# Products of the head weights on TensorE: two heads interleaved in the two halves of the array rows, in place of one head after the other

## The chip, the cores and the metric

The kernel runs on all 8 cores of one Trainium2 chip. Each core works on its own 256 of 2048 tokens and reads what it needs of the rest from memory; no core waits for another. The time of a run is that of its slowest core, in microseconds (us). On a core, TensorE (matmuls and transposes), VectorE (DVE), ScalarE (ACT) and GpSimd (POOL) each work through a list of instructions of their own in order; SyncE (SP) issues most of the loads. They wait for each other only through semaphores.

## The reference

One block over x of shape 2048 x 128: a layer norm, attention with 16 heads of width 64 and a bias by relative position (T5 buckets), gated by the SiLU of a mixture of 8 experts of which each token takes two, plus the residual:

```
xn = layernorm(x)
s  = softmax(q k^T + position_bias) v, joined over heads, @ Wo      q, k, v = xn @ Wq, Wk, Wv
h_e = relu(xn @ W1[e] + b1[e]);  f = sum over the top 2 experts e of gate_e * (h_e @ W2[e] + b2[e])
out = x + s * silu(f)
```

## The kernel before

The kernel never forms q, k or v. For each head it multiplies the weights: A = Wq Wk^T (128 x 128, over the 64 columns of the head), and B = Wv Wo likewise. The scores of a head are then (xq A) x^T, and its output (P x) B. Sixteen heads are eight pairs; the weights of a pair lie in the 128 partitions, the even head's in partitions 0 to 63 and the odd head's in 64 to 127.

The program has two parts. In the **setup** every engine goes through a written list of small jobs (`TENSOR_ORDER`, `SCALAR_ORDER`, `VECTOR_ORDER`, `POOL_ORDER`, and `LOAD_ORDER` for SP's queue). Then comes the **main loop** of 64 steps (eight pairs of heads by eight blocks of 256 tokens), in which TensorE makes scores, the value products and the maxima of the next pair. The jobs of the setup that matter here:

- `a.0` to `a.3` (line 368) and `b.0` to `b.3` (line 379): the products A and B. Job i makes four heads, those of one parity of half i // 2 of the pairs: four matmuls of 64 rows by 128 columns into one PSUM bank. a.0 and b.0 use the lower 64 partitions, a.1 and b.1 the upper, and so on. In the trace each such matmul is two instructions, so a job is "x8", with the tile names WQ,WK or WV,WO.
- ScalarE saves the bank: `a` to Ah (line 591, shown as PH), `b` to B (line 596). For `a`, VectorE then takes the remainder, `a_low` (line 754, shown as PL).
- `x.c`: four transposes of normalised tokens (line 403). ScalarE saves them (xTh, line 605), VectorE the remainder, `x_low` (xTl, line 764). `norm.c` (line 747) normalises four tiles of tokens on VectorE and is needed by x.c.
- `q.p`: the queries of pair p, six matmuls (lines 338 to 340 with PH, PL); saved by ScalarE (Qh, line 601) and VectorE, `q_low` (Ql, line 759).
- `up.e`: the first layer of expert e, twelve matmuls into ST (lines 338 to 340 with W1h, W1l); `down.e`: its second layer, eight matmuls (line 434). `w.e` (line 612) is ScalarE's rounding of W1 of expert e after its load, `w_low.e` (line 304) GpSimd's remainder. `hidden.e` (line 623) is the ReLU.
- `m.i`: the scores of one chunk for the maxima of the first pair (line 442), read by VectorE's `m_max.i`.
- On GpSimd, `v.0` (lines 297 and 299) subtracts a column from WV and precedes b.0.

The small jobs u, xq, a, q, x, b, m, gt and turn share three banks (SM0, SM1, MV) in turn, by their place in `TENSOR_ORDER`: `bank_of` takes the index modulo 3, and `small_bank` makes TensorE wait until the job three places earlier has been read (for an `a` its a_low, for an `x` its x_low, for a `q` its q_low, for a `b` ScalarE's save, for an `m` its m_max).

Of the kernel before, what the change touches and what calls it, by code (L numbers as in the profile page):

```python
# [20 lines left out]
S, D = 2048, 128  # L21
H, DK = 16, 64
# [45 lines left out]
def jobs(text):  # L68

    return [(job.split(".")[0], int(job.split(".")[1])) for job in text.split()]  # L70
# [10 lines left out]


TENSOR_ORDER = jobs(
# [3 lines left out]
SCALAR_ORDER = jobs(  # L87
    "own.0 xq.0 w.0 u.0 a.0 w.1 hidden.0 u.1 stats.1 exp.0 hidden.1 a.1 a.2 x.0 w.2 a.3 w.3 x.1 q.0 x.2 b.0 x.3 "
    "hidden.2 b.1 hidden.3 q.1 w.4 w.5 gt.0 hidden.4 q.2 w.6 xh.0 hidden.5 q.3 xh.1 w.7 xh.2 b.2 hidden.6 q.4 b.3 "
    "q.5 q.6 hidden.7 xh.3 q.7")  # L90
VECTOR_ORDER = jobs(
# [27 lines left out]
def build(nc, x, x_own_d, wqT, wkT, wvT, wo, emb, wr, br, w1, b1, w2, b2, diffs, far_rows, ident_c, out):  # L119
    vec = nc.dram_tensor("bias_by_distance", [H, VEC], F32, kind="Internal").ap()  # L120
    with ExitStack() as ctx:
# [12 lines left out]
        bank_of = lambda *job: SMALL_BANKS[SMALL.index(job) % 3]  # L134


        xe, x_own, xq = t_("xe", [P, NT, D]), t_("x_own", [P, QT, D]), t_("xq", [P, QT, D])
        xqT, xqTh, xqTl = t_("xqT", [P, NQ]), t_("xqTh", [P, NQ], F32R), t_("xqTl", [P, NQ], F32R)
        xh, xl = t_("xh", [P, NT, D], F32R), t_("xl", [P, NT, D], F32R)
# [4 lines left out]
        WQ, WK, WV, WO = (t_(n, [P, NPAIR, D]) for n in ("WQ", "WK", "WV", "WO"))  # L144
# [33 lines left out]
        q_in, k_in, vo_in, route_in, br_in, b1_in, b2_in = (s_(n) for n in ("q_in", "k_in", "vo_in", "route_in", "br_in", "b1_in", "b2_in"))  # L178
# [7 lines left out]
        b_col, wk_ready, wv_ready, xparts, xh_ready = s_("b_col"), s_("wk_ready"), s_("wv_ready"), s_("xparts"), s_("xh_ready")  # L186
        u_ready, u_saved = s_("u_ready"), s_("u_saved")
        a_ready, ah_saved, al_saved, xqh_saved, xql_saved, b_ready, b_saved = s_("a_ready"), s_("ah_saved"), s_("al_saved"), s_("xqh_saved"), s_("xql_saved"), s_("b_ready"), s_("b_saved")
# [27 lines left out]
        with nc.Block() as block:  # L216
# [109 lines left out]
            def _(pe):  # L326
                def small_bank(job):

                    k = SMALL.index(job)
                    if k >= 3:  # L330
                        kind, i = SMALL[k - 3]
                        pe.wait_ge({"u": u_saved, "xq": xql_saved, "a": al_saved, "q": ql_saved, "x": xTl_saved, "b": b_saved,
                                    "m": mx_done, "gt": gT_saved, "turn": row_ready}[kind], i + 1)
                    return bank_of(*job)
# [14 lines left out]
                def own_tokens():  # L349
# [5 lines left out]
                        last = nc.tensor.transpose(bank[:, t * P:(t + 1) * P], xq[:, t, :], ident[:, :])  # L355
                    last.then_inc(xqT_ready, 1)

                def queries_by_keys(i):


                    if i % 2 == 0:
                        pe.wait_ge(wk_ready, i // 2 + 1)
                        pe.wait_ge(q_in, 16)
                    bank = small_bank(("a", i))
                    rows = slice(i % 2 * DK, i % 2 * DK + DK)
                    for j in range(4):
                        p = i // 2 * 4 + j
                        last = nc.tensor.matmul(bank[:, j * D:(j + 1) * D], WQ[rows, p, :], WK[rows, p, :], start=True, stop=True)
                    last.then_inc(a_ready, 1)

                def values_by_output(i):

                    if i == 0:
                        pe.wait_ge(wv_ready, 1)
                    bank = small_bank(("b", i))
                    rows = slice(i % 2 * DK, i % 2 * DK + DK)
                    for j in range(4):
                        p = i // 2 * 4 + j
                        last = nc.tensor.matmul(bank[:, j * D:(j + 1) * D], WV[rows, p, :], WO[rows, p, :], start=True, stop=True)  # L379
                    last.then_inc(b_ready, 1)  # L380

                def route():
                    pe.wait_ge(route_in, 16)
# [91 lines left out]
                def second_bias():  # L475
# [4 lines left out]
                    for t in range(QT):  # L480
                        last = nc.tensor.matmul(CT[:, t * D:(t + 1) * D], gT[:, t * P:(t + 1) * P], b2_s[:, :], start=True, stop=True)
                    last.then_inc(y_ready, 1)

                setup = {"u": bias_by_distance, "xq": lambda i: own_tokens(), "a": queries_by_keys, "b": values_by_output,
                         "route": lambda i: route(), "q": queries, "x": tokens, "up": up, "down": down, "m": first_maxima,
                         "gt": lambda i: turn_gates(), "bias2": lambda i: second_bias(), "turn": turn}
# [532 lines left out]
```

## Time and profile before

| | |
|---|---|
| median of 3 runs | 297.66 us (297.14 to 298.28) |
| span of the profiled execution, slowest core (core 6) | 297.4 us |
| spans of its eight cores | 290.7 to 297.4 us |
| TensorE busy, matmuls | 279.1 us, 94% of the span |
| ScalarE, VectorE, GpSimd busy | 63%, 62%, 58% |
| TensorE's share of the chain that ended last | 87% (DMA 6%) |

The page gives the profiled execution by its span alone; the span lies 0.26 us below the median of the runs. A span runs from a core's first to its last instruction. "Chain" is the sequence of work that ended last, followed back from the end. TensorE's rows are PE (matmul) and PEld (weight load).

### The profile page before, as it was taken

How to read it: one execution, taken by the hardware profiler on the slowest of the kernel's cores; microseconds unless marked ns; L12 is line 12 of the kernel's file. 1: busy time of each engine (PE TensorE's matmuls, PEld its weight loads, DVE VectorE, ACT ScalarE, POOL GpSimd, SP SyncE). 2: the span in 40 equal slices, each digit the busy share in tenths (PEclk: the TensorE clock that was granted, in tenths of full speed). 3: DMA queues.
4: the chain of work that ended last, by engine and by line, in shares of the span. 5: the costliest groups of instructions: out<-in, count | busy, mean ns of one | idle time of the engine just before them, and what ended most of it. 6: DMA issues, size and time to landing. Idle time of an engine off the chain costs nothing.

```text
span 297.4 us, 4085 instructions; the slowest of 8 cores (290.7 to 297.4 us)
## 1 busy us (share of the span) xinstructions
PE 279.1 (94%) x1360; PEld 227.2 (76%) x1360; DVE 185.4 (62%) x449; ACT 186.1 (63%) x339; POOL 172.4 (58%) x143
## 2 busy tenths in 40 slices
PE   0898799999899999999999999999999999999992
PEld 0577698999677888788878887888888788877871
DVE  3385747756777567457846774675568366735673
ACT  1383336645687686667558766866675687669750
POOL 0414103431498596769667866967696767665430
PEclk9999669999999999999999999999999999999998
DMA  6968953110020020002001100300000000000000
GB/s 144 272 150 173 247 128 109 35 35 2 11 70 0 0 78 3 0 1 78 2 0 37 42 2 0 78 3 0 0 0 2 0 0 0 3 1 1 2 0 18
DMA packets 12917, 12.85 MB, mean 43 GB/s; under 512 B 5416, under 2 KB 10288, under 8 KB 12896
## 3 DMA queue, kind: packets, MB, share of 16 engines
q1 hardware_dynamic: 12704, 12.52, 16.6%
q8 instruction: 11, 0.18, 0.3%
q10 hardware_dynamic: 192, 0.07, 0.1%
q14 instruction: 10, 0.08, 0.1%
HBM read 12.38 MB, written 0.20 MB: 42 GB/s over the span
## 4 chain that ended last, share of the span: by engine, by line
PE 87%; DMA 6%; DVE 2%; ACT 2%; SPq 1%; issue 1%; POOL 0%; ACTq 0%
PE CT L520 10%; PE CT L521 10%; PE CT L522 10%; PE ST L501 10%; PE ST L503 10%; PE ST L502 10%; PE SM L442 9%; DMA W<-in_w 6%; PE CT L434 4%; PE MV L534 2%; PE ST L338 2%; PE ST L339 1%; PE ST L340 1%; PE MV L465 1%; PE SM L379 1%; PE MV L379 1%
## 5 line engine op out<-in xcount | busy, mean ns | idle before, releaser
L322 POOL TENSOR_TENSOR PL<-PR,PH 128x512 fp32r<-128x512 f32 x120 | 152.4, 1295 | 64.0 <-ACT PH L678 64.0
L669 ACT ACTIVATE PR<-ST,far 128x512 f32<-128x512 f32 x128 | 81.2, 687 | 64.8 <-PE ST L503 42.4
L835 DVE TENSOR_REDUCE mx<-SM 128x2 f32<-128x512 f32 x123 | 83.0, 688 | 14.6 <-PE SM L442 12.3
L678 ACT ACTIVATE PH<-PR 128x512 fp32r<-128x512 f32 x128 | 74.5, 632 | 0.0
L501 PE MATMUL ST<-Qh,xTh 128*128 128x512 f32 x128 | 52.0, 406 | 0.9 <-ACT PR L669 0.8
L520 PE MATMUL CT<-PH,xh 128*128 128x512 f32 x128 | 51.4, 401 | 0.0
L521 PE MATMUL CT<-PL,xh 128*128 128x512 f32 x128 | 50.8, 397 | 0.0
L502 PE MATMUL ST<-Ql,xTh 128*128 128x512 f32 x128 | 50.6, 395 | 0.0
L503 PE MATMUL ST<-Qh,xTl 128*128 128x512 f32 x128 | 50.6, 395 | 0.0
L522 PE MATMUL CT<-PH,xl 128*128 128x512 f32 x128 | 50.5, 395 | 0.0
L442 PE MATMUL SM<-xTh,Qh 128*128 128x512 f32 x123 | 48.7, 397 | 0.0
L501 PEld LDWEIGHTS ST<-Qh,xTh 128*128 128x128 f32 x128 | 24.1, 188 | 6.8 <-ACT PR L669 1.7
L520 PEld LDWEIGHTS CT<-PH,xh 128*128 128x128 f32 x128 | 24.0, 188 | 6.3 <-ACT ctx_s L652 0.4
L522 PEld LDWEIGHTS CT<-PH,xl 128*128 128x128 f32 x128 | 24.1, 188 | 5.8
L503 PEld LDWEIGHTS ST<-Qh,xTl 128*128 128x128 f32 x128 | 24.1, 188 | 5.7
L521 PEld LDWEIGHTS CT<-PL,xh 128*128 128x128 f32 x128 | 24.1, 188 | 5.2
L502 PEld LDWEIGHTS ST<-Ql,xTh 128*128 128x128 f32 x128 | 24.1, 188 | 5.1
L442 PEld LDWEIGHTS SM<-xTh,Qh 128*128 128x128 f32 x123 | 23.2, 189 | 5.9 <-DVE mx L835 0.4
L304 POOL TENSOR_TENSOR W1l<-W,W1h 128x512 fp32r<-128x512 f32 x8 | 10.1, 1271 | 27.5 <-ACT W1h L612 27.5
L869 DVE TENSOR_TENSOR ST<-ST,tab 128x512 f32<-128x512 f32 (+1 forms) x16 | 9.7, 655 | 17.1 <-PE ST L503 17.1
L824 DVE TENSOR_TENSOR SM<-SM,tab 128x218 f32<-128x218 f32 (+1 forms) x31 | 12.6, 407 | 8.3 <-PE SM L442 8.3
L623 ACT ACTIVATE hT<-ST,b_s 128x256 f32<-128x256 f32 x32 | 12.7, 475 | 8.1 <-PE CT L434 4.7
(137 smaller groups left out, 306.3 us busy)
## 6 DMA issues: line engine op xcount, KB each, us to landing
W<-in_w SPq DMA_DIRECT2D x16, 256.0 KB, 6.9
tab<-bias_by_distance SPq DMA_DIRECT2D x8, 384.0 KB, 3.2
edge<-bias_by_distance SPq DMA_DIRECT2D x16, 90.0 KB, 3.2
xe<-in_x SPq DMA_DIRECT2D x2, 512.0 KB, 8.7
WK<-in_wkT SPq DMA_DIRECT2D x1, 512.0 KB, 6.4
WQ<-in_wqT SPq DMA_DIRECT2D x1, 512.0 KB, 7.9
WV<-in_wvT SPq DMA_DIRECT2D x1, 512.0 KB, 5.2
WO<-in_wo SPq DMA_DIRECT2D x1, 512.0 KB, 6.8
```

Of the source, the lines that this page charges most:

```text
L322: nc.gpsimd.tensor_tensor(PL[:, n % RS, :, h, :], PR[:, n % RP, :, h, :], raw(PH[:, n % RS, :, h, :]), ALU.subtract).then_inc(lo_done, 1)
L442: nc.tensor.matmul(bank[:, :], Qh[:, g, q0:q0 + P], xTh[:, c * CH:(c + 1) * CH], start=True, stop=True).then_inc(sm_ready, 1)
L501: nc.tensor.matmul(bank, xTh[:, k], Qh[:, g, :], start=True, stop=False)
L502: nc.tensor.matmul(bank, xTh[:, k], Ql[:, g, :], start=False, stop=False)
L503: last = nc.tensor.matmul(bank, xTl[:, k], Qh[:, g, :], start=False, stop=True)
L520: nc.tensor.matmul(CT[:, :], xh[:, t, :], hi, start=t == 0, stop=False)
L521: nc.tensor.matmul(CT[:, :], xh[:, t, :], lo, start=False, stop=False)
L522: last = nc.tensor.matmul(CT[:, :], xl[:, t, :], hi, start=False, stop=t == NT - 1)
L623: nc.scalar.activation(hT[:, e % 2, j, :], ST[e % 2][:, j * NQ:(j + 1) * NQ], ACT.Relu, bias=b1_s[:, e, j:j + 1]).then_inc(h_ready, 1)
L669: nc.scalar.activation(PR[:, n % RP, :, h, :], src[:, :, h, :], ACT.Exp, bias=far[:, s, 2 * g + h:2 * g + h + 1]).then_inc(exp_done, 1)
L678: nc.scalar.activation(PH[:, n % RS, :, h, :], PR[:, n % RP, :, h, :], ACT.Copy).then_inc(hi_done, 1)
L835: nc.vector.reduce_max(mx[:, h, t, 2 * c:2 * c + 2], bank[:, :].rearrange("p (s k) -> p s k", s=2), AX).then_inc(mx_done, 1)
```

## The change

`queries_by_keys` and `values_by_output` do nothing for odd i. For even i they wait for the banks of jobs i and i + 1, and then `both_heads` issues the eight matmuls of the two jobs alternately: head of the lower half into one bank, head of the upper half into the other. The semaphore of each job is still raised by its own fourth matmul. The order lists move each odd job next to its even one, which also moves its save on ScalarE and its a_low on VectorE.

```diff
-                def queries_by_keys(i):
-                    if i % 2 == 0:
-                        pe.wait_ge(wk_ready, i // 2 + 1)
-                        pe.wait_ge(q_in, 16)
-                    bank = small_bank(("a", i))
-                    rows = slice(i % 2 * DK, i % 2 * DK + DK)
+                def both_heads(i, first, second, done):
+                    banks = [bank_of(done[0], i), bank_of(done[0], i + 1)]
                     for j in range(4):
                         p = i // 2 * 4 + j
-                        last = nc.tensor.matmul(bank[:, j * D:(j + 1) * D], WQ[rows, p, :], WK[rows, p, :], start=True, stop=True)
-                    last.then_inc(a_ready, 1)
+                        for h in range(2):
+                            rows = slice(h * DK, h * DK + DK)
+                            last = nc.tensor.matmul(banks[h][:, j * D:(j + 1) * D], first[rows, p, :], second[rows, p, :],
+                                                    start=True, stop=True)
+                            if j == 3:
+                                last.then_inc(done[1], 1)
+                def queries_by_keys(i):
+                    if i % 2:
+                        return
+                    pe.wait_ge(wk_ready, i // 2 + 1)
+                    pe.wait_ge(q_in, 16)
+                    small_bank(("a", i))
+                    small_bank(("a", i + 1))
+                    both_heads(i, WQ, WK, ("a", a_ready))
...
 VECTOR_ORDER = jobs(
-    "own.0 xq.0 stats.0 a_low.0 stats.1 shift.0 scale.0 norm.0 norm.1 a_low.1 a_low.2 x_low.0 norm.2 a_low.3 "
+    "own.0 xq.0 stats.0 a_low.0 a_low.1 stats.1 shift.0 scale.0 norm.0 norm.1 x_low.0 a_low.2 a_low.3 norm.2 "
```

`values_by_output` is changed in the same way with WV, WO and `("b", b_ready)`. Its b.1 moves from behind x.3 to b.0, and b.3 from behind down.5 to b.2.

**TensorE, from x.2 to m.0 of the setup, before** (names: tile written <- tiles read; ident,xe is a transpose of tokens, WO,WV a `b` job, ST an `up`; in brackets the semaphores that are waited for):

```order
L403 MATMUL SM<-ident,xe 128x128 [waits al_saved,xe_ready]
L403 MATMUL SM<-ident,xe 128x128 x3
L379 MATMUL MV<-WO,WV 128x128 [waits xTl_saved,wv_ready]
L379 MATMUL MV<-WO,WV 128x128 x3
L338 MATMUL ST<-xqTh,W1h 128x256 [waits h_ready,w1_split]
...
L403 MATMUL SM<-ident,xe 128x128 [waits ql_saved,xe_ready]
L403 MATMUL SM<-ident,xe 128x128 x3
L379 MATMUL SM<-WO,WV 128x128 [waits xTl_saved]
L379 MATMUL SM<-WO,WV 128x128 x3
L442 MATMUL MV<-xTh,Qh 128x512 [waits b_saved,qh_saved,xTh_saved]
```

The same place after:

```order
L411 MATMUL SM<-ident,xe 128x128 [waits al_saved,xe_ready]
L411 MATMUL SM<-ident,xe 128x128 x3
L365 MATMUL MV<-WO,WV 128x128 [waits ql_saved,xTl_saved,wv_ready]
L365 MATMUL SM<-WO,WV 128x128
L365 MATMUL MV<-WO,WV 128x128
...
L338 MATMUL ST<-xqTh,W1h 128x256 [waits h_ready,w1_split]
...
L411 MATMUL SM<-ident,xe 128x128 [waits xTl_saved,xe_ready]
L411 MATMUL SM<-ident,xe 128x128 x3
L450 MATMUL MV<-xTh,Qh 128x512 [waits b_saved,qh_saved,xTh_saved]
```

The wait for q_low.0 (ql_saved) stood at x.3, behind up.2; it now stands at b.0, ahead of up.2. The second `b` group ahead of m.0 is gone.

**TensorE at the second half of the heads, before** (down.4, b.2, m.12, and further on down.5, b.3, m.15, q.5):

```order
L434 MATMUL CT<-W,hT 128x128 x4
L379 MATMUL SM<-WO,WV 128x128 [waits ql_saved]
L379 MATMUL SM<-WO,WV 128x128 x3
L442 MATMUL SM<-xTh,Qh 128x512 [waits mx_done,xTh_saved]
...
L434 MATMUL CT<-W,hT 128x128 x4
L379 MATMUL MV<-WO,WV 128x128 [waits mx_done]
L379 MATMUL MV<-WO,WV 128x128 x3
L442 MATMUL SM<-xTh,Qh 128x512 [waits ql_saved,xTh_saved]
L338 MATMUL SM<-xqTh,PH 128x256 [waits mx_done,al_saved]
```

The first of these places after:

```order
L442 MATMUL CT<-W,hT 128x128 [waits h_ready] x3
L442 MATMUL CT<-W,hT 128x128 x4
L365 MATMUL SM<-WO,WV 128x128 [waits mx_done,ql_saved]
L365 MATMUL SM<-WO,WV 128x128 x7
L450 MATMUL MV<-xTh,Qh 128x512 [waits mx_done,xTh_saved]
```

Both jobs stand behind down.4, with the waits of two banks ahead of them; the group behind down.5 is gone.

**VectorE between norm.1 and q_low.0, before** (xe is norm, PL is a_low, xTl is x_low, Ql is q_low):

```order
L748 MEMSET xe 128x4
L754 TENSOR_TENSOR PL<-SM,PH 128x4x128 [waits ah_saved]
L754 TENSOR_TENSOR PL<-MV,PH 128x4x128 [waits ah_saved]
L764 TENSOR_TENSOR xTl<-SM,xTh 128x512 [waits xTh_saved]
L747 TENSOR_SCALAR xe<-xe,mv,rs 128x127 [waits scale_ready]
L747 TENSOR_SCALAR xe<-xe,mv,rs 128x127 x3
L748 MEMSET xe 128x4
L754 TENSOR_TENSOR PL<-SM,PH 128x4x128 [waits ah_saved]
L764 TENSOR_TENSOR xTl<-MV,xTh 128x512 [waits xTh_saved]
```

And after:

```order
L756 MEMSET xe 128x4
L772 TENSOR_TENSOR xTl<-MV,xTh 128x512 [waits xTh_saved]
L762 TENSOR_TENSOR PL<-SM,PH 128x4x128 [waits ah_saved] x2
L755 TENSOR_SCALAR xe<-xe,mv,rs 128x127 [waits scale_ready]
L755 TENSOR_SCALAR xe<-xe,mv,rs 128x127 x3
L756 MEMSET xe 128x4
L772 TENSOR_TENSOR xTl<-MV,xTh 128x512 [waits xTh_saved]
```

One a_low moved out of this stretch (a_low.1, now ahead of stats.1), and a_low.3 moved ahead of norm.2. norm.3 and q_low.0 follow in both.

## Rows read from the trace of the kernel before

**Rows 1.** Spans and granted TensorE clock of three cores.
```profile
core 0: 290.8 us, clock 0.994
...
core 3: 294.9 us, clock 0.998
...
core 6: 297.4 us, clock 0.979
```

**Rows 2.** Busy time by stretch, core 6 (stretch, PE, PEld, DVE, ACT, POOL, clock, DMA, GB/s).
```profile
32.00:40.00 8.00, 8.00 (x35) 7.12 (x34) 5.40 (x31) 3.20 (x7) 0.00 (x0) 0.51 1.02 256
...
42.30:73.70 31.40, 31.30 (x244) 28.87 (x244) 20.95 (x47) 17.54 (x38) 10.10 (x8) 1.00 0.14 44
...
100.00:290.00 190.00, 189.98 (x857) 153.20 (x856) 121.45 (x252) 131.92 (x232) 132.59 (x105) 1.00 0.05 13
```

**Rows 3.** Chain that ended last, core 6 (start us, us, what).
```profile
19.64 10.08 DMA W<-in_w
...
30.89 0.70 DVE xTl L764
...
31.73 1.73 PE MV L379 x8
...
36.31 0.85 PE SM L403 x4
37.17 2.00 PE SM L379 x8
39.17 0.72 PE MV L442
...
58.74 1.08 PE SM L379 x8
59.83 0.43 PE SM L442
...
61.67 0.23 PE MV L442
...
64.63 1.09 PE MV L379 x8
...
73.95 0.23 PE ST L501
```

**Rows 4.** TensorE in order of time, core 6: a.1 (SM), a.2 (MV); b.0.
```profile
22.11 0.37 PE L368 MATMUL MV<-WK,WQ 64*128 64x128 f32 x1
22.21 0.27 PE L368 MATMUL SM<-WK,WQ 64*128 64x128 f32 x1
22.32 0.27 PE L368 MATMUL MV<-WK,WQ 64*128 64x128 f32 x1
...
31.73 1.73 PE L379 MATMUL MV<-WO,WV 64*128 64x128 f32 x8 [2.93 <-DVE xTl L764]
```

**Rows 5.** VectorE in order of time, core 6.
```profile
31.50 1.10 DVE L747 TENSOR_SCALAR xe<-xe,mv,rs 128x127 f32<-128x127 f32 x4
32.53 0.68 DVE L759 TENSOR_TENSOR Ql<-SM,Qh 128x512 fp32r<-128x512 f32 x1
...
57.93 0.68 DVE L835 TENSOR_REDUCE mx<-SM 128x2 f32<-128x512 f32 x1
```

**Rows 6.** VectorE in order of time, core 0.
```profile
22.82 4.51 DVE L747 TENSOR_SCALAR xe<-xe,mv,rs 128x127 f32<-128x127 f32 x4
...
29.49 0.68 DVE L759 TENSOR_TENSOR Ql<-SM,Qh 128x512 fp32r<-128x512 f32 x1
```

**Rows 7.** Chain of core 0: b.0 and the main loop's first scores.
```profile
28.71 1.09 PE MV L379 x8
...
66.27 0.23 PE ST L501
```

**Rows 8.** The same two pieces on core 2's chain.
```profile
31.04 1.25 PE MV L379 x8
...
70.12 0.23 PE ST L501
```

More of the change, by code:

```diff
@@ L83 @@
 TENSOR_ORDER = jobs(
[3 rows of a table removed]
[3 rows of a table added]
 SCALAR_ORDER = jobs(
-    "own.0 xq.0 w.0 u.0 a.0 w.1 hidden.0 u.1 stats.1 exp.0 hidden.1 a.1 a.2 x.0 w.2 a.3 w.3 x.1 q.0 x.2 b.0 x.3 "
-    "hidden.2 b.1 hidden.3 q.1 w.4 w.5 gt.0 hidden.4 q.2 w.6 xh.0 hidden.5 q.3 xh.1 w.7 xh.2 b.2 hidden.6 q.4 b.3 "
+    "own.0 xq.0 w.0 u.0 a.0 a.1 w.1 hidden.0 u.1 stats.1 exp.0 hidden.1 x.0 a.2 a.3 w.2 w.3 x.1 q.0 x.2 b.0 b.1 x.3 "
+    "hidden.2 hidden.3 q.1 w.4 w.5 gt.0 hidden.4 q.2 w.6 xh.0 hidden.5 q.3 xh.1 w.7 xh.2 b.2 b.3 hidden.6 q.4 "
     "q.5 q.6 hidden.7 xh.3 q.7")
 VECTOR_ORDER = jobs(
[1 row of a table removed]
[1 row of a table added]
     "x_low.1 norm.3 q_low.0 x_low.2 compare.0 pick.0 x_low.3 sum.0 m_max.0 m_max.1 m_max.2 sum.1 m_max.3 q_low.1 "
@@ L356, in own_tokens @@
                     last.then_inc(xqT_ready, 1)
-                def queries_by_keys(i):
-                    if i % 2 == 0:
-                        pe.wait_ge(wk_ready, i // 2 + 1)
-                        pe.wait_ge(q_in, 16)
-                    bank = small_bank(("a", i))
-                    rows = slice(i % 2 * DK, i % 2 * DK + DK)
+                def both_heads(i, first, second, done):
+                    banks = [bank_of(done[0], i), bank_of(done[0], i + 1)]
                     for j in range(4):
                         p = i // 2 * 4 + j
-                        last = nc.tensor.matmul(bank[:, j * D:(j + 1) * D], WQ[rows, p, :], WK[rows, p, :], start=True, stop=True)
-                    last.then_inc(a_ready, 1)
+                        for h in range(2):
[12 more added lines that the diff above has]
+                    both_heads(i, WQ, WK, ("a", a_ready))
                 def values_by_output(i):
+                    if i % 2:
+                        return
                     if i == 0:
                         pe.wait_ge(wv_ready, 1)
[L375 to L380, printed above, removed]
+                    small_bank(("b", i))
+                    small_bank(("b", i + 1))
+                    both_heads(i, WV, WO, ("b", b_ready))
                 def route():
```

6 rows, old and new, of the table TENSOR_ORDER are left out of this document.

## The prediction, made before the changed kernel was run

> **What bounds the kernel.** I read the cores first: the time is that of the slowest, core 6 with 297.4 us, while the others end from 290.7 us on [rows 1]. Then the stretches: from 100 to 290 us TensorE is busy 189.98 of 190 us [rows 2]; the change touches nothing there. Then each core's chain, for the start of the main loop's first scores. On core 0 they start at 66.27 us and the span ends 224.5 us later [rows 1, 7]; on core 6 they start at 73.95 us and it ends 223.5 us later [rows 1, 3]. So the cores differ in the setup, and the change acts in the setup alone. In it the reader is to see a point from which TensorE never rests again: the start of b.0. From there to the first scores it is one line of TensorE's work: 37.56 us on core 0 (66.27 - 28.71) [rows 7], 39.08 on core 2 [rows 8], 42.22 on core 6 (73.95 - 31.73) [rows 3]. The extra on core 6 is clock: between 32 and 40 us it was granted 0.51, the lower of the two levels, 1.2 GHz [rows 2], after TensorE had been idle for 2.93 us ahead of b.0 [rows 4]. It had waited for a load of W1 (10.08 us, landed at 29.72), because x.1's save stands behind w.3 on ScalarE; then came x_low.1 at 30.89, whose end released b.0's bank [rows 3].
>
> Hence: what TensorE saves ahead of b.0 is hidden behind that load, and on the other cores behind norm.2 on VectorE; what it saves or loses from b.0 on counts in full.
>
> **Do two heads really overlap?** The trace before shows it by accident. a.1 (upper rows, SM) and a.2 (lower rows, MV) stand back to back, and MV's first matmul starts at 22.11, while one of SM's still starts at 22.21, and MV's next at 22.32 [rows 4]. So two instructions of different halves start 0.1 us apart and lie over one another for most of their 0.27 us; alone, eight take 1.08 us, 0.135 each [rows 3]. So a pair of jobs should take what one takes: 1.08 us at the full clock, 2.00 at the lower [rows 3]. From both sides: 8 x 0.11 = 0.9 us if a start in each half follows at every 0.11 us, 2.17 us if the alternate order does not overlap at all. I take 1.08, since the rows show overlap.
> The Trainium skill (TensorE: Matmul & The Clock Gate, Part 3: Packing small matmuls — row/col tiling) says that matmuls start and end strictly in program order, and only weight loads are pulled ahead. By that rule a.2's first could not start ahead of one of a.1's; rows 4 show that it did, so here the measurement decides. By the rule, only alternate order gives any overlap, and the change would gain the whole second half of each pair; by the rows, the pair a.1, a.2 had part of it already. That part lies ahead of b.0, so the sum is the same by both.
>
> **Part 1, the a jobs.** a.1 now runs beside a.0, a.2 beside a.3. TensorE saves at most 2.00 us at a.1 and as much at a.3 (a job at the lower clock), all ahead of b.0. On core 6 the load lands at 29.72 whatever TensorE did, so 0. The cost: VectorE now has a_low.1 (a remainder of 512 columns, as q_low's 0.68 us [rows 5], of which 0.6 counts in a row of them) ahead of stats.1, so norm.0 and norm.1 come 0.6 us later; a_low.3 stands ahead of norm.2. In sum the work ahead of x_low.1 is unchanged. Four tiles of norm take 1.10 us on core 6 (norm.3) [rows 5], but norm.2 takes 4.51 on core 0 [rows 6], where GpSimd works at the same time (WV and two W1 remainders); it ends with GpSimd's work. Begun 0.6 us later on core 6 it may meet GpSimd there too; x_low.1, which waits for the load until 30.89, covers that [rows 3]. Cost 0; without that cover, 0.6 us, or on core 6 up to 3.4 (4.51 - 1.10).
>
> **Part 2, b.0 with b.1.** Here the change adds a wait. b.1 takes the bank of q.0, so both must wait for q_low.0; it was x.3's wait, covered by up.2. On VectorE q_low.0 stands behind x_low.1 and norm.3: on core 6 it ends at 32.53 + 0.68 = 33.21 [rows 5]. Behind b.0 in TensorE's line stand up.2, x.3, m.0 and everything else. So the pair starts at 33.25 in place of 31.73, 1.52 us later. Then at the lower clock: pair 2.00, up.2 2.85 (31.73 + 1.73 = 33.46 to 36.31), x.3 0.86, m.0 about 0.46 (twice 0.23; its 0.72 before had the entry cost told below): it ends at 39.42. Before it ended at 39.89 [rows 3]. TensorE is 0.47 us of low clock ahead, which is 0.24 us once the clock is back. Bounds: 0.35 if the pair takes 1.8; a loss of 0.75 us (1.5 at the low clock) if it does not overlap.
> On core 0: norm.2 ends as before, x_low.1 no longer has a_low.3 ahead of it, q_low.0 ends about 0.6 us earlier than 30.17 [rows 6]; pair at 29.6, in place of 28.71. Loss 0.9, saved 1.09 and the entry cost 0.2: gain 0.4.
>
> **Part 3, b.2 with b.3.** Both banks are free in time: b.3's needs m_max.10, which ends at 57.93 + 0.68 = 58.61 [rows 5], and down.4 ends at 58.74 [rows 3]. The pair takes 1.08, b.3's own group behind down.5 falls away: 1.09 saved. The first matmul after each 64-row group costs 0.43 in place of 0.23 [rows 3]; there is one group less: 0.20. ScalarE saves b.3 in its idle time before hidden.6. Nothing else is late: m.15 needs m_max.13 and q.5 needs q_low.4, both done by then. Gain 1.29 us; bounds 0.2 (no overlap) and 1.5 (pair 0.9).
>
> **Sum**, against core 6's own 297.4 us: 0 - 0.24 - 1.29 = -1.53, so 295.9 us. The span stands 0.26 below the median, which would make it 296.1; I say 295.9, since the bounds of the pair reach further down than up.
>
> **Rivals.**
> - *The clock comes back sooner.* On core 6 the low clock was granted until about 42.3 us [rows 2]; on core 2 it was short and cost 39.08 - 37.56 = 1.5 us [rows 7, 8]. Before, the 64-row job b.1 stood in the middle of the low stretch of core 6; now up.2 comes with less sparse work around it. If the clock rises at 39 us, up.3 and what follows run at full speed 3.3 us sooner, 1.6 us more: 294.2. Against: TensorE starts 1.5 us later. Another core then ends last: core 3's 294.9 less about 1.7 is 293.2, so it does not go below that.
> - *More idleness, more low clock (slower).* TensorE rests longer: ahead of b.0 on core 6 for 2.93 + 1.52 = 4.45 us and more [rows 4], and on core 0, with x.2 done, for the 1 to 2 us of norm.3 and q_low.0. A stretch of low clock that begins there and lasts as on core 6 costs 42.22 - 37.56 = 4.66 us. On core 3 that gives 294.9 - 1.7 + 4.7 = 297.9; on core 6, a low stretch longer by another 6.8 us than before gives 295.9 + 3.4 = 299.3. It decides from a lengthening of 3 us on. For it: the low clock on core 6 followed just such a gap. Against: on core 6 it is at the lower clock already when the longer gap ends, and the gap on cores like 0 stays below core 6's 2.93.
>   The Trainium skill (TensorE: Matmul & The Clock Gate, Why this matters for your kernels) warns of idle gaps between bursts of matmuls; this rival is that rule at work.
> - *The change does not overlap.* Alternate order gives two serial jobs: core 6 loses 0.75 and gains 0.2: 298.0. Rows 4 speak against it.
> - *The gain goes elsewhere.* The pair at b.0 waits longer than q_low.0's old end (x_low.1 or norm.3 meets GpSimd's w_low.3), up to 1.3 us; 0.24 becomes a loss of about 0.5 and the sum 296.7.
>
> **How the numbers follow.** Forecast 0.42, clock sooner 0.22, more low clock 0.14 (slower by over 0.5% in half of it), no overlap 0.05, gain elsewhere 0.17. A measurement tells about 0.5% from no change: 296.17 and 299.15 are the bounds. The forecast of 295.9 +- 0.6 lies below the lower one in 0.27 of its 0.42; with 0.22 of the second rival and 0.03 of the last, faster is 0.52. Slower is 0.08, with a little of the third. The rest, 0.40, is no change. Range: from 293.8 (clock sooner, pair at 0.9) to 298.4 (the third rival on core 3, no overlap).
>
> **What the profile after would show.** The L365 rows of one pair alternate between two banks and end within 1.1 us at full clock. At b.0, TensorE's releaser is q_low.0 (Ql), not xTl, at about 33.2 us on a core like 6 and 29.6 on one like 0. The stretch from b.0 to the first scores falls from 37.56 to about 35.0 us on a core at full clock (1.09 + 0.20 less, twice). One 0.43 us row of L450 is left in place of two behind the b groups of the second half. The prediction is wrong if a pair takes about 2.2 us, if the slowest core's low clock begins or ends elsewhere than between 32 and 42 us, or if another core becomes the slowest with a later b.0.

## The result and the profile after

The changed kernel takes 297.93 us, the kernel before 297.01 us beside it (medians of 20 runs each): a ratio of 1.0032, 95% interval 1.0020 to 1.0044. That is 0.9 us slower; I had forecast 295.9 us. Being under 0.5% it counts as no change by the bound of the prediction, but the interval lies wholly above 1, so the change went the other way. (Executions in which one die ran disturbed are left out of every ratio here.)

First the cores of the changed kernel, as in [rows 1]: span and mean granted clock.

```profile
core 2: 292.3 us, clock 0.987
...
core 5: 297.3 us, clock 0.987
```

The slowest is core 5, 0.1 us from core 6 of before; but the fastest, core 2, is 1.6 us above the fastest of before (290.7), and the mean of the eight is 294.5 us against 292.9. So a loss is spread over the cores. The stretches of core 5, with the columns of [rows 2], lead to the place:

```profile
30.00:34.60 4.60, 0.66 (x4) 0.42 (x4) 4.60 (x12) 0.97 (x2) 1.92 (x2) 0.91 0.98 181
34.60:40.00 5.40, 5.35 (x31) 5.16 (x32) 2.81 (x22) 1.09 (x2) 0.00 (x0) 0.50 0.78 202
40.00:72.00 32.00, 31.91 (x255) 29.39 (x254) 23.09 (x52) 19.46 (x43) 10.09 (x8) 0.99 0.24 69
100.00:290.00 190.00, 189.99 (x856) 153.18 (x856) 121.38 (x252) 131.87 (x232) 132.16 (x104) 1.00 0.05 13
```

From 100 to 290 us nothing changed (189.99 against 189.98 us busy). In the 4.6 us ahead of the pair b.0, b.1 TensorE works for 0.66 us and VectorE for all 4.60, and in the 5.4 us behind it TensorE is granted half the clock. TensorE's rows of core 5 in order of time (start, length, idle time before and its releaser in brackets), as in [rows 4]:

```profile
23.20 1.11 PE L411 MATMUL MV<-ident,xe 128*128 128x128 f32 x4 [1.57 <-DVE xe L756]
24.24 2.08 PE L365 MATMUL SM<-WK,WQ 64*128 64x128 f32 x16
...
32.33 0.66 PE L411 MATMUL SM<-ident,xe 128*128 128x128 f32 x4 [2.59 <-DVE xe L756]
34.65 0.55 PE L365 MATMUL MV<-WO,WV 64*128 64x128 f32 x1 [1.66 <-DVE Ql L767]
34.66 0.58 PE L365 MATMUL SM<-WO,WV 64*128 64x128 f32 x1
34.99 0.42 PE L365 MATMUL MV<-WO,WV 64*128 64x128 f32 x1
```

There are three rests: 1.57 us ahead of x.0, 2.59 ahead of x.2, both for a norm on VectorE, and 1.66 ahead of b.0 for q_low.0 (Ql). The last stands on seven of the eight cores at 1.65 or 1.66 us, since after x.2 TensorE waits for norm.3 and q_low.0; core 0 has 6.07. Before, on the same core 5, b.0 followed x.2 with no rest:

```profile
27.93 0.63 PE L403 MATMUL SM<-ident,xe 128*128 128x128 f32 x4 [0.68 <-DVE PL L754]
28.53 1.13 PE L379 MATMUL MV<-WO,WV 64*128 64x128 f32 x8
```

The 0.42 us row is at the lower level, 1.2 GHz (0.50 in the stretch from 34.60). Core 7 is the one core that stayed at 2.4 GHz behind b.0; its rows:

```profile
33.72 0.34 PE L365 MATMUL MV<-WO,WV 64*128 64x128 f32 x1 [1.65 <-DVE Ql L767]
33.73 0.37 PE L365 MATMUL SM<-WO,WV 64*128 64x128 f32 x1
33.90 0.27 PE L365 MATMUL MV<-WO,WV 64*128 64x128 f32 x1
...
55.19 1.16 PE L365 MATMUL SM<-WO,WV 64*128 64x128 f32 x16
56.28 0.51 PE L450 MATMUL MV<-xTh,Qh 128*128 128x512 f32 x1
...
68.94 0.48 PE L509 MATMUL ST<-Qh,xTh 128*128 128x512 f32 x1
```

The change does what it says: the two halves start within 0.04 us of each other, and the 16 instructions of b.2 with b.3 take 1.09 us (56.28 - 55.19), what 8 took in [rows 3]. On this core the scores start 35.22 us behind b.0; counted in the same way (start to start of these rows, which is 0.2 us less than in the chain) it was 37.35 before, on core 0:

```profile
28.68 1.13 PE L379 MATMUL MV<-WO,WV 64*128 64x128 f32 x8
...
66.03 0.48 PE L501 MATMUL ST<-Qh,xTh 128*128 128x512 f32 x1
```

So 2.13 us were saved there. The seven cores at the lower clock needed 36.8 to 37.8 us, core 5 the most.

VectorE on core 5, as [rows 5, 6] of before, says what came late:

```profile
26.98 1.29 DVE L762 TENSOR_TENSOR PL<-SM,PH 128x512 fp32r<-128x512 f32 x2 [1.31 <-ACT PH L599]
28.19 4.08 DVE L755 TENSOR_SCALAR xe<-xe,mv,rs 128x127 f32<-128x127 f32 x4
32.20 0.68 DVE L772 TENSOR_TENSOR xTl<-MV,xTh 128x512 fp32r<-128x512 f32 x1
...
32.80 1.10 DVE L755 TENSOR_SCALAR xe<-xe,mv,rs 128x127 f32<-128x127 f32 x4
33.83 0.68 DVE L767 TENSOR_TENSOR Ql<-SM,Qh 128x512 fp32r<-128x512 f32 x1
```

VectorE itself rests 1.31 us for ScalarE's save of a.2 and a.3, then takes both remainders, and only at 28.19 begins norm.2. It takes 4.08 us beside GpSimd's work (27.31 to 31.92 us), where norm.3, beside none, takes 1.10. In [rows 6] norm.2 began at 22.82. Part of that is a later landing of the tokens on core 5, so the start of stats.0 on each core is the fair zero: from there norm.2 began 13.7 or 13.8 us later on five cores and 12.4 to 13.6 on the other three; on the cores of before 11.2 to 12.6. The chain that ended last on core 5 shows the same line, and where it was released (start, length, what); [rows 3] was a load and then TensorE:

```profile
22.02 1.13 DVE xe L755 x5
...
23.20 1.11 PE MV L411 x4
24.31 2.06 PE SM L365 x16
26.37 0.59 ACT PH L599
26.98 1.29 DVE PL L762 x2
28.27 3.99 DVE xe L755 x4
...
32.80 1.10 DVE xe L755 x4
33.89 0.62 DVE Ql L767
...
59.87 0.43 PE MV L450
...
72.71 0.23 PE ST L509
```

From a norm (22.02) over x.0, the pair a.2, a.3 (2.06 us, at the lower clock), its save and its remainders to norm.2: this is the new critical line. The load of W1 that bounded core 6 before [rows 3] is no longer in it.

To compare kernels I read two stages on every core and took the mean of the eight: from stats.0 to the first matmul of b.0 (or of the pair), and from there to the first scores. The profiles are one execution each, and the spread of the loads leaves about 1 us in a stage; the ratios are of five rounds. "Low" counts the cores granted the lower clock behind b.0.

| kernel | ratio to before (95%) | stats.0 to b.0 | b.0 to scores | low |
|---|---|---|---|---|
| before | 1 | 17.60 | 38.22 | 2 |
| after | 1.0032 (1.0020 to 1.0044) | 19.89 | 36.97 | 7 |
| late_b | 0.9967 (0.9940 to 0.9994) | 18.01 | 36.45 | 0 |
| b_pairs | 0.9990 (0.9966 to 1.0015) | 20.07 | 36.05 | 3 |
| a_pairs | 1.0034 (1.0003 to 1.0065) | 17.84 | 38.11 | 4 |
| serial | 1.0071 (1.0039 to 1.0103) | 19.72 | 37.86 | 7 |
| up_first | 0.9940 (0.9917 to 0.9964) | 19.42 | 34.42 | 2 |
| keep_warm | 0.9965 (0.9936 to 0.9995) | 19.25 | 35.40 | 2 |
| b_up_first | 0.9920 (0.9897 to 0.9943) | 19.53 | 34.19 | 0 |
| early_up_first | 0.9899 (0.9862 to 0.9935) | 18.67 | 34.21 | 0 |

Before and after: 55.82 and 56.86 us in sum, 1.04 us more, against 0.9 us measured. b.0 comes 2.3 us later, and only 1.25 us of the 2.1 come back. Taken apart in the means of the eight cores: from x.2 to b.0 it is 2.86 us in place of 1.02, so 1.84 of the 2.3 us are the longer wait at b.0 itself, and 0.45 stand ahead of x.2. The stretch from b.0 on is 1.75 us above its 35.22 of full clock, in before 0.87 above 37.35 (0.1 of that by a later wait on core 4, at full clock): about 0.9 us more for the clock. The other sums follow their ratios within 0.4 us, save b_pairs (0.6 us too high) and a_pairs (0.9 us too low). For three kernels with up.2 ahead of b.0, its 12 matmuls (1.42 us at full clock) count in the first column; the sums compare.

### The profile page after: what moved, and what is told of

Read it like the earlier page. It is cut to its first block, busy times and chain, and to the rows that moved or that the text cites. A ratio compares the mean times of both kernels' runs of the same rounds, so it can differ in the third digit from the quotient of the medians.

```text
span 297.3 us, 4087 instructions; the slowest of 8 cores (292.3 to 297.3 us)
## 1 busy us (share of the span) xinstructions
PE 275.1 (93%) x1360; PEld 223.5 (75%) x1360; DVE 189.2 (64%) x449; ACT 185.8 (62%) x339; POOL 172.2 (58%) x143
## 4 chain that ended last, share of the span: by engine, by line
PE 85%; DVE 8%; DMA 4%; ACT 1%; issue 1%; SPq 1%; ACTq 0%
PE CT L528 10%; PE CT L529 10%; PE CT L530 10%; PE ST L509 10%; PE ST L511 10%; PE ST L510 10%; PE SM L450 9%; PE CT L442 4%; DMA xe<-in_x 4%; PE MV L542 2%; DVE xe L755 2%; PE SM L365 1%; PE ST L338 1%; PE MV L473 1%; DVE st L703 1%; PE ST L340 1%
## 5 line engine op out<-in xcount | busy, mean ns | idle before, releaser
L843 DVE TENSOR_REDUCE mx<-SM 128x2 f32<-128x512 f32 x122 | 82.3, 689 | 12.6 <-PE SM L450 10.4
L450 PE MATMUL SM<-xTh,Qh 128*128 128x512 f32 x122 | 48.1, 396 | 0.0
L877 DVE TENSOR_TENSOR ST<-ST,edge 128x180 f32<-128x180 f32 x16 | 5.7, 354 | 16.3 <-PE ST L511 16.3
```

What stands on the lines that cost most here:

```text
L450: nc.tensor.matmul(bank[:, :], Qh[:, g, q0:q0 + P], xTh[:, c * CH:(c + 1) * CH], start=True, stop=True).then_inc(sm_ready, 1)
L843: nc.vector.reduce_max(mx[:, h, t, 2 * c:2 * c + 2], bank[:, :].rearrange("p (s k) -> p s k", s=2), AX).then_inc(mx_done, 1)
L877: return nc.vector.tensor_tensor(part, part, table, ALU.add)
```

## The experiments

**late_b.** Only b.2 and b.3 are paired; all else is as before.

```diff
-    ... down.4 b.2 m.12 up.6 m.13 q.4 m.14 down.5 b.3 m.15 ...
+    ... down.4 b.2 b.3 m.12 up.6 m.13 q.4 m.14 down.5 m.15 ...
```

> Only b.2 and b.3 are a pair here; everything ahead of down.4 is as before. Both theories, the one of the bank wait (the loss sits at b.0, where the pair waits for q_low.0) and the one of VectorE's order (the loss comes with the pairs of the a jobs), expect what the prediction's part 3 said: 1.29 us less than before, some 295.7 us, ratio 0.9957. If it is the same as before, b.3 was hidden or the pair takes about 2.2 us.

Measured: 0.9967 (0.9940 to 0.9994), 296.54 against 297.31 us. At full clock b.0 to scores is 36.17 in place of 37.35: 1.18 us, where part 3 of the prediction had 1.29. This part stands; the loss lies in the rest.

**b_pairs and a_pairs.** The two remaining parts, each alone: both b pairs with the a jobs and VectorE's order as before; the a pairs with VectorE's order of after and the b jobs as before.

```diff
 b_pairs, against before
-    ... q.0 x.2 b.0 up.2 x.3 b.1 m.0 ...
+    ... q.0 x.2 b.0 b.1 up.2 x.3 m.0 ...
 a_pairs, against before
-    "xq.0 u.0 a.0 up.0 u.1 route.0 up.1 a.1 a.2 x.0 a.3 x.1 ...
+    "xq.0 u.0 a.0 a.1 up.0 u.1 route.0 up.1 x.0 a.2 a.3 x.1 ...
-    ... a_low.0 stats.1 shift.0 scale.0 norm.0 norm.1 a_low.1 a_low.2 x_low.0 norm.2 a_low.3
+    ... a_low.0 a_low.1 stats.1 shift.0 scale.0 norm.0 norm.1 x_low.0 a_low.2 a_low.3 norm.2
```

> The b jobs in pairs, the a jobs and VectorE's order as before. Theory of the bank wait: TensorE waits 1.6 us for q_low.0 ahead of b.0 and falls to the lower clock there, so the loss of the whole change is here already: ratio 1.00 to 1.004. Theory of VectorE's order: without the pairs of the a jobs the loss is gone, ratio 0.993 to 0.997 (up to 2.5 us less on TensorE's line, less 1 us of wait).

> The a jobs in pairs, with VectorE's order of the change; the b jobs one after the other at their places of before. Theory of the bank wait: no pair waits at b.0, so the same as before within 0.2%. Theory of VectorE's order: norm.2 begins later, since it stands behind a_low.2 and a_low.3, which wait for the pair, and behind a_low.1; b.0 starts 1 to 2 us later, ratio 1.003 to 1.007.

Measured: b_pairs 0.9990, a_pairs 1.0034. So pairing b.0 with b.1 gives back 0.23% of late_b's 0.33% (the intervals of the two overlap, so this is not certain), and the a pairs cost 0.34% by themselves, in place of nothing (the interval lies just above 1). The two multiply to 1.0024, near after's 1.0032, which fits two causes, not one. In a_pairs the rests ahead of x.0 (up to 2.62 us) and x.2 (up to 3.15 us) are there as in after, b.0 waits for nothing, and four cores have the lower clock behind b.0. But the table shows next to nothing of the loss: b.0 comes 0.24 us later than in before and the stretch behind it is no longer (38.11 against 38.22 us), since the four cores are at the lower clock for 3.4 us each and the two of before for 3.4 and 10.2. The ratio says that the a pairs cost; the one profiled execution does not say where.

**serial.** After, with the two loops of `both_heads` swapped, so that all of one head's half is issued ahead of the other's.

```diff
-                    for j in range(4):
-                        p = i // 2 * 4 + j
-                        for h in range(2):
+                    for h in range(2):
+                        for j in range(4):
+                            p = i // 2 * 4 + j
```

> The changed kernel with the same waits and places, but the eight matmuls of a pair issued head by head, four and four. If alternate order is what gives the overlap, b.2 with b.3 takes 2.17 us in place of 1.08 and the kernel is 2 us slower than the changed one (twice 1.08 from b.0 on): ratio to before 1.008 to 1.011. If TensorE overlaps neighbouring heads whatever their order, as it did in part for a.1 and a.2 in the kernel before, the pair takes some 1.6 us: ratio 1.005 to 1.007.

Measured: 1.0071 (1.0039 to 1.0103), 299.09 against 296.92 us. Core 7's pair b.2, b.3 in TensorE's rows in order of time:

```profile
55.83 1.68 PE L366 MATMUL SM<-WO,WV 64*128 64x128 f32 x16
57.44 0.51 PE L451 MATMUL MV<-xTh,Qh 128*128 128x512 f32 x1
```

The pair takes 1.61 us (57.44 - 55.83), between the alternate order's 1.09 and twice 1.09. Head by head, two jobs overlap by about half a job, as [rows 4] showed for a.1 and a.2; the alternate order gives the other half. Twice 0.52 us is 0.35% of the time, and serial stands 0.39% above after. The rival that the change does not overlap is out.

**up_first.** After, with up.2 ahead of the b pair, so that TensorE works while q_low.0 is made.

```diff
-    ... down.0 q.0 x.2 b.0 b.1 up.2 x.3 m.0 ...
+    ... down.0 q.0 x.2 up.2 b.0 b.1 x.3 m.0 ...
```

> The changed kernel with up.2 ahead of the pair b.0, b.1, so that 1.4 us of matmuls cover the wait for q_low.0. Theory of the bank wait: TensorE's 1.66 us of idleness at the pair is gone, and the low clock that it brings on most cores with it: 1.5 to 3 us less than the changed kernel, ratio to before 0.993 to 0.998. Theory of VectorE's order: the start of up.2 still hangs on norm.2, and the gain is only the 1.4 us of cover: ratio 0.998 to 1.00.

Measured: 0.9940 (0.9917 to 0.9964), 295.36 us: one job moved takes 0.9% off after. The rest ahead of the pair is 0 to 0.88 us instead of 1.66, and two cores instead of seven have the lower clock. By the stages 53.84 us, 3.0 less than after. About half of that is clock: the mean from b.0 on stands 0.20 us above the full-clock cores' 34.22, in after 1.75 above 35.22. The other half is the wait, and what differs ahead of it. That is still two things in one edit, hence the next.

**keep_warm.** After, with up.2's 12 matmuls issued once more, ahead of the pair, into a bank that the real up.2 then overwrites. They are useless work.

```diff
                     if i == 0:
+                        pe.wait_ge(w1_split, 3)
+                        pe.wait_ge(h_ready, NJ)
+                        for j in range(NJ):
+                            split_product(ST[0][:, j * NQ:(j + 1) * NQ], (W1h[:, 0, j * P:(j + 1) * P], W1l[:, 0, j * P:(j + 1) * P]),
+                                          (xqTh[:, :], xqTl[:, :]))
                         pe.wait_ge(wv_ready, 1)
```

> The changed kernel, with the twelve matmuls of up.2 issued once more ahead of the pair b.0, b.1; what they write is overwritten by up.2 itself. TensorE works in place of waiting for q_low.0, but its line from the pair on is as long as in the changed kernel. If the lower clock after the wait costs as much as its length, half of up_first's gain comes back: 0.8 to 1.6 us less than the changed kernel, ratio to before 0.998 to 1.000, and few cores at the lower clock after b.0. If only the length of the wait counts, the ratio stays at 1.003.

Measured: 0.9965 (0.9936 to 0.9995), 296.59 us; after is at 1.0032. Twelve matmuls more, and the kernel is 0.67%, 2.0 us, faster. TensorE's rows of core 7:

```profile
30.52 0.37 PE L338 MATMUL ST<-xqTh,W1h 128*128 128x256 f32 x1
...
31.90 0.28 PE L340 MATMUL ST<-xqTh,W1l 128*128 128x256 f32 x1
32.42 0.34 PE L365 MATMUL MV<-WO,WV 64*128 64x128 f32 x1 [0.25 <-DVE Ql L772]
...
33.51 0.38 PE L338 MATMUL ST<-xqTh,W1h 128*128 128x256 f32 x1
```

The useless matmuls (30.52 to 32.18) fill the wait, which still ends with q_low.0 (Ql), and the pair takes 1.09 us (32.42 to 33.51). The clock from 30 to 42 us on core 4 of keep_warm and of after (same columns as the stretches above):

```profile
30.00:42.00 12.00, 9.68 (x82) 8.97 (x82) 9.57 (x37) 5.73 (x14) 2.35 (x2) 1.00 0.98 224
```

```profile
30.00:42.00 12.00, 10.29 (x69) 9.44 (x68) 7.88 (x36) 3.96 (x9) 0.00 (x0) 0.72 0.84 189
```

1.00 against 0.72. From b.0 to the scores the mean is 35.40 us against 36.97, 1.57 us less with the same matmuls behind b.0, and two cores in place of seven at the lower clock: that difference is clock. This shows that the wait for q_low.0 costs about as much again through the lower clock that follows as by its own 1.66 us; which of the two is larger the intervals do not tell. It is the prediction's rival of more idleness and more low clock at work. The Trainium skill (TensorE: Matmul & The Clock Gate, Why this matters for your kernels) warns of idle gaps between bursts of matmuls, longer ones than these. Here waits of 1.66 us, behind others of up to 2.59, were enough to cost about 2.0 us, and the measurement decides.

**b_up_first and before_up_first.** Is up.2's place a gain by itself? b_up_first is b_pairs with up.2 ahead of the pair; before_up_first is before with up.2 ahead of the single b.0.

```diff
 b_up_first, against b_pairs
-    ... q.0 x.2 b.0 b.1 up.2 x.3 m.0 ...
+    ... q.0 x.2 up.2 b.0 b.1 x.3 m.0 ...
 before_up_first, against before
-    ... q.0 x.2 b.0 up.2 x.3 b.1 m.0 ...
+    ... q.0 x.2 up.2 b.0 x.3 b.1 m.0 ...
```

> The kernel of the run b_pairs (the a jobs as before) with up.2 ahead of b.0 and b.1. The bank wait's theory: the wait of 1.1 to 1.6 us for q_low.0 is covered, so the two b pairs give their whole 2.4 us: ratio 0.989 to 0.993, 1.5 to 2 us below b_pairs. If the clock, and not the wait, had eaten the gain of the early pair, it stays at 0.996 or above.

> The kernel before, no pairs, with up.2 ahead of b.0. There b.0 waits only for x_low.1, 0 to 0.4 us on seven cores of eight. If the gain of up_first, b_up_first and early_up_first is that of the pairs once their wait is covered, this is the same as before: 0.998 to 1.001. If up.2's place alone gives it (core 6 of the kernel before rested 2.9 us ahead of b.0, and fell to the lower clock), it is 0.992 to 0.996.

Measured: b_up_first 0.9920 (0.9897 to 0.9943), 294.62 us, no core at the lower clock behind b.0, 34.2 us to the scores on every core. before_up_first 0.9977 (0.9945 to 1.0010), which is not told from no change. So the place of up.2 gives little where there is no wait to cover, and 0.70% where the pair has put one in. b_up_first also gives the worth of both b pairs when their wait is covered: 0.8%, or 2.4 us, of which the place of up.2 has 0.7 by before_up_first, and up to 1.6 by that run's interval.

**a_early and early_up_first.** The a side: a.2 and a.3 stand ahead of x.0 on TensorE and ScalarE, and their remainders ahead of x_low.0 on VectorE, so that norm.2 waits for neither x.0 nor the pair. a_early is a_pairs with this; early_up_first is all four pairs with this and with up.2 ahead of the b pair.

```diff
 on TensorE, on ScalarE, on VectorE
-    ... up.1 x.0 a.2 a.3 x.1 ...
+    ... up.1 a.2 a.3 x.0 x.1 ...
-    ... hidden.1 x.0 a.2 a.3 w.2 ...
+    ... hidden.1 a.2 a.3 x.0 w.2 ...
-    ... norm.1 x_low.0 a_low.2 a_low.3 norm.2 ...
+    ... norm.1 a_low.2 a_low.3 x_low.0 norm.2 ...
```

> The kernel of the run a_pairs, with the pair a.2, a.3 ahead of x.0 on TensorE, ScalarE and VectorE, as a.1 and a.2 stood in the kernel before. Theory of VectorE's order: a_low.2 and a_low.3 no longer wait for x.0, the pair and ScalarE's save, norm.2 begins about 1.5 us sooner than in a_pairs, and TensorE works where it rested ahead of x.0: ratio back to 0.998 to 1.001. Rival, that a_low.1 ahead of stats.1 is what costs: it still stands there, ratio stays at 1.003.

> All four pairs, with both repairs: a.2, a.3 ahead of x.0, and up.2 ahead of b.0, b.1. If the two losses are separate (VectorE's order, and the bank wait), the repairs add up: up_first's 0.994 less 0.003 gives 0.990 to 0.992, the same as b_up_first. If TensorE's rest in the a stage does not matter once b.0 is covered, it is 0.994 as up_first.

Measured: a_early 1.0013 (0.9972 to 1.0054), which tells it neither from a_pairs nor from before, though in its profile b.0 comes 1.7 us sooner after stats.0 than in a_pairs (16.16 against 17.84) and the two stages sum to 54.66 us, 1.3 less. early_up_first 0.9899 (0.9862 to 0.9935), 293.77 us: the lowest ratio of this study, 1.0% below before and 1.3% below after. Its interval overlaps that of b_up_first (0.9920), so it is not shown that the a pairs add anything. TensorE on its core 5:

```profile
20.89 0.66 PE L412 MATMUL SM<-ident,xe 128*128 128x128 f32 x4 [0.17 <-DVE xe L757]
...
27.69 0.66 PE L412 MATMUL SM<-ident,xe 128*128 128x128 f32 x4 [1.79 <-DVE xe L757]
...
30.01 0.34 PE L366 MATMUL MV<-WO,WV 64*128 64x128 f32 x1 [0.25 <-DVE Ql L768]
```

The rests ahead of x.0 and b.0 are 0.17 and 0.25 us where after has 1.57 and 1.66 on this core; one of 1.79 is left ahead of x.2. Over the eight cores they are not gone (up to 1.79 us ahead of x.0 and 2.01 ahead of b.0, and one of 0.9 to 1.2 ahead of x.1), and yet no core is at the lower clock behind b.0. VectorE of the same core:

```profile
21.94 0.69 DVE L763 TENSOR_TENSOR PL<-MV,PH 128x512 fp32r<-128x512 f32 x1
22.55 0.68 DVE L763 TENSOR_TENSOR PL<-SM,PH 128x512 fp32r<-128x512 f32 x1
23.15 0.68 DVE L773 TENSOR_TENSOR xTl<-SM,xTh 128x512 fp32r<-128x512 f32 x1
23.75 3.88 DVE L756 TENSOR_SCALAR xe<-xe,mv,rs 128x127 f32<-128x127 f32 x4
```

From the first remainder to norm.2 VectorE does not rest, and norm.2 begins 11.65 us after stats.0 (12.10 on this core) in place of 13.8.

**a_low1_late.** a_pairs with a_low.1 behind norm.1 instead of ahead of stats.1, the one term that part 1 of the prediction had named.

```diff
-    ... stats.0 a_low.0 a_low.1 stats.1 shift.0 scale.0 norm.0 norm.1 x_low.0 ...
+    ... stats.0 a_low.0 stats.1 shift.0 scale.0 norm.0 norm.1 a_low.1 x_low.0 ...
```

> The kernel of the run a_pairs, with a_low.1 back behind norm.1. stats.1, norm.0 and norm.1 come 0.6 us sooner, but the pair a.2, a.3 waits for a_low.1's bank. If a_low.1 ahead of stats.1 is what costs in a_pairs: ratio 1.000 to 1.001. If it is the place of a_low.2 and a_low.3 ahead of norm.2 and behind the pair: 1.003, as a_pairs.

Measured: 1.0015 (0.9974 to 1.0056): inconclusive, the interval holds both a_pairs and before.

**a_pairs_warm, before_warm, early_up_warm.** Does the lower clock explain the cost of the a pairs as well? Twelve useless matmuls each ahead of the waits of x.0 and of x.2, in a_pairs, in before, and in early_up_first.

```diff
+                    bank = small_bank(("x", c))
+                    if c in (0, 2):
+                        for _ in range(6):
+                            for j in range(2):
+                                nc.tensor.matmul(bank[:, j * NQ:(j + 1) * NQ], xqTh[:, 0:P], xqTh[:, :], start=True, stop=True)
                     pe.wait_ge(xe_ready, c + 1)
-                    bank = small_bank(("x", c))
```

> The kernel of the run a_pairs with twelve more matmuls (128 x 256, of tokens already there) ahead of x.0 and twelve ahead of x.2, in the bank of that x, before TensorE waits for the norm; the transposes overwrite what they write. If the low clock after TensorE's rests is what costs in a_pairs: ratio down from 1.0034 to 0.998 to 1.001, and no core at the lower clock after b.0. If it is the later norm.2 on VectorE: 1.003 again, or above.

> The kernel before with the same twenty-four matmuls. Its TensorE rests less at these places, and in its profiled execution two cores of eight were at the lower clock after b.0. If the low clock hits few cores but the slowest one, this gains 0.2 to 0.5%; if the added matmuls come in the way of a line that is busy at the lower clock, it is 1.000 to 1.003.

> early_up_first with the same twenty-four matmuls. No core was at the lower clock after b.0 there, so there is nothing to win: 0.989 to 0.992, the same as early_up_first or slightly above, where the added matmuls delay x.0 or x.2.

Measured: a_pairs_warm 1.0056 (1.0018 to 1.0095), before_warm 1.0092 (1.0058 to 1.0125), early_up_warm 0.9901 (0.9861 to 0.9940). In before they cost 0.92%, 2.7 us, for 24 matmuls. TensorE of core 6 of before_warm at x.2:

```profile
28.05 1.70 PE L404 MATMUL SM<-xqTh 128*128 128x256 f32 x12 [1.53 <-DVE PL L758]
29.59 0.60 PE L407 MATMUL SM<-ident,xe 128*128 128x128 f32 x4
```

x.2 stood behind its bank, which comes free with a_low.3 (PL) only at 28.05, and the useless 1.54 us then push x.2 and all behind it. Here the filler does not fill a wait, it follows it. On the slow cores the one ahead of x.0 costs too: on cores 1 and 4 (297.9 and 297.8 us) it ran at the lower clock and held x.0 up by 2.7 us. In a_pairs_warm one core in place of four has the lower clock, but the ratio does not fall. Against the 0.9% that the same filler costs in before, the medians give 0.2% in a_pairs and nothing in early_up_first, and the intervals tell neither from nothing. That fits waits that swallow it, but does not say how much of a_pairs' 0.34% was clock.

**early_x3_first.** early_up_first with x.3 ahead of the b pair too, and x_low.3 ahead of compare.0.

```diff
-    ... x.2 up.2 b.0 b.1 x.3 m.0 ...
+    ... x.2 up.2 x.3 b.0 b.1 m.0 ...
```

> early_up_first with x.3 too ahead of b.0 and b.1 on all engines, and x_low.3 ahead of compare.0 on VectorE. The 0.2 to 2 us that TensorE still waited for q_low.0 in early_up_first get 0.4 us more cover: 0 to 0.4 us less, ratio 0.988 to 0.990. If x.3's later wait for norm.3 takes it back, it is the same.

Measured: 0.9952 (0.9926 to 0.9977), 295.22 us, 0.5% worse than early_up_first (the intervals just overlap). b.0 to scores is the same (34.28 against 34.21), stats.0 to b.0 is 19.69 against 18.67, of which x.3's own transposes are 0.4. With x.3 ahead of it the pair also takes other banks in the turn of three: b.1 now has x.2's and waits for x_low.2, one job behind q_low.0 on VectorE, as its row on core 5 shows. More cover is no gain when it makes the covered wait longer.

```profile
32.02 1.16 PE L366 MATMUL SM<-WO,WV 64*128 64x128 f32 x16 [0.42 <-DVE xTl L773]
```

## Why the prediction was wrong

Two terms of its sum failed: part 2, which put the wait at b.0 at a net gain of 0.24 us and gave the lower clock after it no term, and part 1, which put the a pairs at 0. In their place the runs show a b.0 that starts 2.3 us later in the mean and about 0.9 us more of low clock, and a cost of 0.34% (1.0 us, by the interval 0.1 to 1.9) for the a pairs.

- **Two heads overlap: right.** 16 instructions in 1.09 us, I had 1.08. The rival that they don't overlap is out by serial.
- **Part 3, b.2 with b.3: right.** 1.18 us of stage and 0.33% (1.0 us) measured alone, forecast 1.29.
- **Part 2, the added wait: there, but mis-sized, and this step failed.** b.0 did wait for q_low.0, and on a core at full clock the stretch to the scores fell to 35.46 us as the chain counts it, where I had said 35.0. But I priced the wait on core 6 alone, where 1.52 us of it stood against 1.99 us saved, all at the lower clock and so counted by half, and for a core like 0 at 0.9 us, with q_low.0 0.6 us sooner than before. In the mean of the cores it is 1.84 us. I gave it no cost by clock in the sum, and said of the longer rests that the gap on cores like 0 "stays below core 6's 2.93", with 0.14 for more low clock. Seven of eight cores had the lower clock behind b.0 instead of two. Filling the wait with useless matmuls gave 2.0 us back, covering it with up.2 2.7 us, of which the place of up.2 by itself may be 0.7. I had judged one gap against one gap of core 6; what stands in the profile of after is a row of rests on each core (on core 5, 1.57, 2.59 and 1.66 us ahead of x.0, x.2 and b.0).
- **Part 1, the a pairs at cost 0: wrong.** Alone they cost 0.34%, 1.0 us. The term I named, a_low.1 ahead of stats.1 (0.6 us), is not all. I wrote that the work ahead of x_low.1 is unchanged "in sum"; it is, but norm.2 now stands behind a_low.3 too, and a_low.2 and a_low.3 wait for a pair that TensorE issues behind x.0, where a.1 and a.2 stood ahead of it. On core 5 norm.2 stands behind x.0, the pair, its save and 1.31 us of rest. The cover I named was a load of W1 on core 6; I set the sum on the slowest core of one execution, and the slowest core of after hangs on VectorE.
- **The rival of more low clock came, but as one part.** Seven cores lost 1.5 to 2.6 us each against full clock, rather than one 4.66: the mechanism was named, with too little chance. The forecast's gains were real (2.1 us at full clock), and went to a later b.0 (2.3 us in the mean) and to the clock (0.9 us).
- **The point "from which TensorE never rests again" is not quite one.** On core 4 of before b.0 starts only 15.5 us after stats.0 (17.0 to 19.1 on the others), and TensorE waits again for an x_low at m.1; the stretch takes 38.11 us at full clock, 0.8 more than on core 0. So an earlier b.0 does not count in full.
- **Slips of arithmetic.** The upper end of the range, 298.4 us, lies below the 299.3 that the text itself gives for a longer low clock on core 6, and the last rival's sum is 296.6 by its own terms, not 296.7. Neither bears on the outcome.
- **Two of the signs of being wrong came true**: another slowest core with a later b.0 (core 5, 34.65 us in place of 31.73), and a low clock of the slowest core that begins elsewhere (by the 0.91 and 0.99 of the stretches of core 5, from 33.8 to 40.6 us in place of 32 to 42).

What stays open: where a_pairs' 0.34% comes from, the clock (four low cores in place of two) or VectorE's later norms. a_early, a_low1_late and a_pairs_warm were meant to tell it, and their intervals are wider than the effect; its profiled execution shows neither a later b.0 nor a longer stretch behind it to speak of. That the lower clock causes part of the loss of the b wait is shown by keep_warm; for the a pairs both causes are only argued.

## What to carry to other kernels

Price a new wait on TensorE by its length and by what the clock does after it, over all cores and with the other rests nearby; then look for a job whose inputs are ready and put it into the wait. When two jobs are joined, both inherit the later of their inputs and the later of their banks: list what stood between them, on every engine, and what waits for each. Take the sum on several cores: the slowest core of one execution may hang on something that the change does not touch.

## What the runs showed of the hardware that I had not expected

- Useless matmuls made a kernel faster: 12 of them in a 1.66 us wait took 2.0 us off (keep_warm, against after). 24 others, placed where TensorE is not free, cost 2.7 us (before_warm).
- 64-row matmuls of the two halves overlap even when issued head by head: 1.61 us for two jobs, between 2.18 without overlap and 1.09 in alternate order.
- Rests of about the same length did not give the same clock: core 7 of after rested 2.82, 1.09 and 1.65 us ahead of x.0, x.2 and b.0, was at 1.2 GHz ahead of x.2 and at 2.4 GHz behind b.0 (first row below). Core 4 rested 2.24, 2.46 and 1.66 us, was at 2.4 GHz ahead of x.2 and at 1.2 GHz behind b.0 (the other two).

```profile
22.20:28.80 6.60, 6.26 (x35) 5.71 (x36) 4.48 (x13) 3.61 (x8) 2.35 (x3) 0.50 0.75 151
...
24.00:30.70 6.70, 3.78 (x30) 3.37 (x30) 6.32 (x11) 3.25 (x7) 4.54 (x4) 1.00 0.72 154
...
32.10:37.60 5.50, 5.50 (x33) 5.28 (x33) 2.69 (x22) 1.09 (x2) 0.00 (x0) 0.50 0.92 204
```
